# Low-part products of the key and value projections over 128 rows of the latents instead of 64

### What does this kernel compute?

```python
kv_latent = x @ w_kv_down                                  # 256 -> 64
k_c = (kv_latent @ w_kv_up_k).reshape(b, s, HEADS, HEAD_DIM)
v_c = (kv_latent @ w_kv_up_v).reshape(b, s, HEADS, HEAD_DIM)
...
scores = jnp.einsum('bqhd,bkhd->bhqk', q, k) * scale
attn = jax.nn.softmax(scores, axis=-1)
out = jnp.einsum('bhqk,bkhd->bqhd', attn, v_c).reshape(b, s, HEADS * HEAD_DIM)
return out @ w_out
```

### What was edited?

Both low-part products of the key and value projections contract over all 128 rows of `wb_lo` and `kv` instead of the first 64. The sum so gains the term low x low.

```diff
                 elif name[0] == "k":
                     wait(pe, kv_lo_done, k.b + 2)
                     cols = slice(n * P, (n + 1) * P)
-                    last = product(ps[:, bank, :], [(wb_hi[:, 0, cols], kv[:, :]), (wb_lo[0:LAT, 0, cols], kv[0:LAT, :])], 2)
+                    last = product(ps[:, bank, :], [(wb_hi[:, 0, cols], kv[:, :]), (wb_lo[:, 0, cols], kv[:, :])], 2)
                 elif name[0] == "v":
                     for i in range(2):
                         tokens = slice((2 * n + i) * P, (2 * n + i + 1) * P)
                         last = product(ps[:, bank, i * D:(i + 1) * D],
-                                       [(kv[:, tokens], wb_hi[:, 1, :]), (kv[0:LAT, tokens], wb_lo[0:LAT, 1, :])], 2)
+                                       [(kv[:, tokens], wb_hi[:, 1, :]), (kv[:, tokens], wb_lo[:, 1, :])], 2)
```

### Where does the old version spend its time?

The page is one execution under the profiler, slowest core; times in us unless marked ns, Lnnn a source line. Parts: engine busy times, 40 slices in busy tenths (PEclk is TensorE's granted clock), DMA queues, the critical chain, the costliest instruction groups (busy, mean ns, idle before and its releaser), DMA issues.

```text
span 855.7 us, 12423 instructions
## 1 busy us (share of the span) xinstructions
PE 811.5 (95%) x4324; PEld 549.2 (64%) x4324; DVE 524.8 (61%) x923; ACT 457.0 (53%) x853; POOL 406.2 (47%) x306
## 2 busy tenths in 40 slices
PE   2778999999999999999999999999999999999997
PEld 2435555565565565565555554457898988989887
DVE  2476777877867777777777767477334343343332
ACT  1205677767767767767767767664133242242321
POOL 7573555465466366366366474137414234133211
PEclk9957999999999999999999999999999999999999
DMA  5295364464454554544644647200001001001010
GB/s 176 37 157 116 54 98 59 80 83 64 77 78 63 83 72 66 88 66 70 87 62 71 89 58 148 91 20 20 31 1 31 30 1 31 0 31 31 0 32 25
DMA packets 40529, 52.99 MB, mean 62 GB/s; under 512 B 12360, under 2 KB 23880, under 8 KB 40480
## 3 DMA queue, kind: packets, MB, share of 16 engines
q1 hardware_dynamic: 40224, 52.11, 35.6%
q10 hardware_dynamic: 256, 0.26, 0.2%
HBM read 16.39 MB, written 4.47 MB: 24 GB/s over the span
## 4 chain that ended last, share of the span: by engine, by line
PE 80%; DMA 7%; ACT 6%; DVE 3%; POOL 2%; issue 2%; SPq 0%; ACTq 0%; POOLq 0%; DVEq 0%
PE ps L478 30%; PE ps L590 13%; PE ps L504 12%; PE ps L582 11%; PE ps L650 11%; DMA stack<-neg_max 6%; ACT probs L714 3%; PE ps L484 1%; POOL stack L1032 1%; PE ps L541 1%; ACT h_hi L673 1%; DMA w_raw<-w2t 1%; ACT h_raw L668 1%; ACT neg_max L745 1%; ACT pv_sb L678 1%
## 5 line engine op out<-in xcount | busy, mean ns | idle before, releaser
L916 DVE TENSOR_REDUCE maxima<-ps 128x1 f32<-128x512 f32 x512 | 320.0, 682 | 101.6 <-PE ps L582 99.4
L714 ACT ACTIVATE probs<-ps 128x512 f32<-128x512 f32 x512 | 273.0, 608 | 122.0 <-PE ps L590 121.8
L590 PE MATMUL ps<-stack 113*128 113x512 f32 x512 | 217.4, 428 | 9.9 <-DMA stack<-neg_max 8.6
L582 PE MATMUL ps<-stack 112*128 112x512 f32 x512 | 208.9, 415 | 1.3 <-DVE maxima L916 1.3
L590 PEld LDWEIGHTS ps<-stack 113*128 113x128 f32 x512 | 96.7, 190 | 142.1 <-ACT probs L714 68.4
L504 PE MATMUL ps<-probs,v_ones 128*32 128x512 f32 x1024 | 136.4, 605 | 0.0
L764 ACT ACTIVATE silu_sb<-ps 128x512 f32<-128x512 f32 x64 | 38.3, 598 | 164.0 <-PE ps L478 164.0
L1041 POOL CAST stack<-rope_rows 48x4096 fp32r<-48x4096 f32 x32 | 115.7, 3619 | 13.2 <-DMA rope_rows<-r_hi 9.6
L582 PEld LDWEIGHTS ps<-stack 112*128 112x128 f32 x512 | 99.9, 196 | 24.2 <-DVE maxima L916 7.4
L957 DVE TENSOR_TENSOR hid<-ps,silu_sb 128x512 f32<-128x512 f32 x64 | 44.2, 690 | 93.3 <-PE ps L478 86.7
L1012 POOL TENSOR_TENSOR h_lo<-h_raw,h_hi 128x512 fp32r<-128x512 f32 x32 | 40.9, 1288 | 95.7 <-ACT h_hi L673 95.4
(11 more groups left out here) (109 smaller groups left out, 1028.5 us busy)
## 6 DMA issues: line engine op xcount, KB each, us to landing
stack<-parts SPq DMA_DIRECT2D x96, 256.0 KB, 7.5
x<-x_in SPq DMA_DIRECT2D x8, 512.0 KB, 10.7
attn<-pv_sb SPq DMA_DIRECT2D x32, 128.0 KB
inv<-inv_dram SPq DMA_DIRECT2D x16, 256.0 KB
out<-x SPq DMA_DIRECT2D x7, 512.0 KB, 3.1
gate_now<-gates_dram SPq DMA_DIRECT2D x16, 128.0 KB, 4.3
wmod_sb<-wmod SPq DMA_DIRECT2D x1, 1024.0 KB, 10.0
rope_rows<-r_hi SPq DMA_DIRECT2D x32, 32.0 KB, 2.0
```

Source lines behind the costliest of these rows:

```text
L582: nc.tensor.matmul(ps[:, MAXB + max_turn[at], :], stack[mg][0:MROW, j, 0, qt * P:(qt + 1) * P], stack[mg][0:MROW, j, 1, :], start=True, st ...
L590: nc.tensor.matmul(ps[:, SCB + sc_turn[at], :], stack[g][0:MROW + 1, j, 1, kt * P:(kt + 1) * P], stack[g][0:MROW + 1, j, 0, :], start=True ...
L714: nc.scalar.activation(probs[:, s % 2, j, :], ps[:, SCB + sc_turn[J * s + j], :], ACT.Exp, scale=SCALE).then_inc(exp_done, 1)
L916: nc.vector.tensor_reduce(out=maxima[mg % 2][:, qt, j:j + 1], in_=ps[:, MAXB + max_turn[at], :], axis=AX.X, op=ALU.max).then_inc(max_free, 1)
```

### What were the times without the change?

| what | value |
|---|---|
| time, median of 3 runs | 860.49 us (860.36 to 860.83) |
| the profiled execution: time, span | 857.46 us, 855.7 us |
| TensorE products (PE) | 811.5 us busy, 95% |
| VectorE (DVE) / ScalarE (ACT) / GpSimd (POOL) | 61% / 53% / 47% busy |
| PE on the chain that ended last | 80% of the span; DMA stack<-neg_max 6% |
| idle time of PE before L590 until DMA stack<-neg_max | 8.6 us in all |
| PE busy in 40 slices, in tenths | 2778999999999999999999999999999999999997 |
| granted clock of TensorE from 124 us on, by stretches | 1.00 |
| 64-row products: `kv,wb_lo` 512 columns / `wb_lo,kv` 256 columns | x16, mean 511 ns / x32, mean 394 ns |
| 128-row products: `kv,wb_hi` 512 columns / `wb_hi,kv` 256 columns | x16, mean 430 ns / x32, mean 344 ns |

### Did it help?

Faster: a run takes 1.8% less time than it did.

| | median | lowest to highest | ratio to the kernel before |
|---|---|---|---|
| before | 860.66 us | 860.36 to 862.63 us | |
| after | 845.39 us | 844.64 to 845.96 us | 0.9819 (0.9800 to 0.9839) |

The profiled execution of after took 845.96 us, with a span of 844.2 us. The spans of the two profiled executions differ by 855.7 - 844.2 = 11.5 us, which is less than the medians do.

The account below looks back on a forecast made before the run. TensorE was taken to bound the attention stage, about 62 to 560 us. Seven sequences at 1.56 us save 10.9 us, a small part of a possible 4.1 us comes back: 850.3 us, range 847.5 to 854.5 us.

Parts of the forecast that it names:

- price of a single change: In the key and value tasks: each change between 64 and 128 rows costs about 0.1 us, which the change removes.
- Seven bodies at 1.56 us each, 10.9 us: Full attention stage: two key tasks at 0.20 us and two value tasks at 0.58 us saved in each of seven sequences.
- A part coming back through the maxima's transfer: Third group's maxima, v0 before their scores: if the transfer always limits, 4.1 us lost, about 853.7 us; a small part expected.
- The first sequence counted nothing: Projection of the first of eight sequences: it runs beside loads and waits, so no gain is counted for it.
- The strongest way to a slower kernel: Attention stage: granted clock falls from 1.00 to 0.97, 498 us take 15 us longer, time 865 us; slower given 0.03.

### Why was the forecast right in kind and too small?

**What gave the time: no more changes between 64 and 128 rows.** The forecast compared the tasks with others whose products all have 128 rows, and took 0.20 us for a key task and 0.58 us for a value task. That was right: the key task went from 0.75 to 0.56 us, the value task from 1.14 to 0.57 us. Its price of a single change, about 0.1 us, was too low by half, which did not touch the sums. In the value task before, the products started 0.21, 0.31, 0.31 and 0.31 us apart, and after 0.12, 0.12, 0.12 and 0.21 us: three changes of rows at 0.19 us each. With 64 rows kept and only the order inside the value task turned round, so that its two products of 64 rows stand together and two changes are left, the task took 0.96 us, twice 0.19 us above the 0.57 us. The second of the two short products lasted 0.28 us, as one of 128 rows does, where products behind a change lasted 0.38 us. So it is the change that costs, not the short product. The Trainium skill (TensorEngine Tiling (Array Packing), Key Properties: "Mode switching requires drain") says that changing the tiling mode drains TensorE. If a product over 64 rows among products over 128 counts as such a change, the trace agrees, with the 0.19 us.

**Seven bodies at 1.56 us each, 10.9 us: right in the full bodies, a little less at the ends.** ScalarE splits the latents of each sequence, and the starts of these splits mark the bodies. From the split of sequence 2 to that of sequence 7, five bodies, before took 315.6 and 315.9 us in two traces and after 308.0 and 308.9 us: 7.3 us, or 1.46 us each. The body ahead of them gave 0.5 us (60.3 against 59.8 us, means of two) and what follows them 1.3 us (397.2 against 396.0 us), not 1.56 us each. The 1.3 us lie in the attention's end, which took 107.9 and 108.8 us before and 106.9 and 107.1 us after; the feed-forward part behind it took 288.2 or 289.7 us with either kernel. In all 9.1 us. With 128 rows in these seven bodies alone the kernel took 8.7 us less (ratio 0.9903, interval 0.9872 to 0.9935).

**A part coming back through the maxima's transfer: as guessed, but not where.** The forecast left 0.7 us for it, and named the third group of heads, since the first value task lies between that group's maxima and its scores. There TensorE waits in no full body of after. The body ahead of the five lost 1.0 us of its 1.56 us, and there after has two waits that before has not, in its timeline of PE:

```profile
112.14 0.50 PE L590 MATMUL ps<-stack 113*128 113x512 f32 x1 [0.30 <-DMA stack<-neg_max]
126.36 0.51 PE L590 MATMUL ps<-stack 113*128 113x512 f32 x1 [0.74 <-DMA stack<-neg_max]
```

They belong to the fourth group and to the first group of the next body (0.30 and 0.38 us in the second trace of after). No key or value task lies between those transposes and their scores, so it is the transfer that comes later against TensorE there. Two kernels that keep 64 rows in this body have the second wait too (0.56 us with 128 rows in the first body alone, 0.51 us with the order turned round), so it isn't shown that the shorter tasks bring it; what delays the transfer was not tried.

**The first sequence counted nothing: this step failed.** "Beside loads and waits" was taken to mean that nothing of it lies on the path. From its first key task to the split of sequence 1, before took 49.28 and 49.15 us, after 46.55 and 46.41 us, and a kernel with 128 rows in the first body alone 46.50 us: 2.7 us. Two traces that reach that first task at the same time, 33.05 us before and 33.03 us after, give 2.6 us for this stretch. The times of that kernel are less clear: 1.7 us less by the ratio, with an interval that just reaches zero. The last value task of the sequence alone gave 1.0 us (1.87 to 0.86 us), because TensorE runs at half clock there, 1.2 GHz, and each change costs more. At the second key task the opposite happens: TensorE arrives earlier and waits 6.9 us instead of 5.4 us for the same `parts`, which VectorE writes. About 1 us of the 2.7 lies behind the last value task, where the granted clock of after is 1.00 from 60 to 64 us and 0.87 from 68 to 72 us, and that of before 0.50 up to 72 us. That the clock gives most of the 2.7 us was tried on the kernel before, with idle products in TensorE's waits: half the clock for 13 us less, as much as in after, and only 0.9 us gained in the same stretch. From 60 to 64 us the clock was 0.55 in that trial, though, so how the 1 us behind the task divides between the clock and the changes stays open.

**The sum.** 9.1 us of the later bodies and 2.7 us of the first make 11.8 us. Counted so, the forecast would have been 848.7 us, inside its range; the measured 845.39 us lies 3.3 us lower still, and a second timing gave 847.16 us. The traces of before and after differ by 13.1 us (means of two spans each, 856.2 and 843.05 us); the 1.3 us between lie ahead of the first key task, where both kernels do the same. The times differ by 15.3 us, or by 13.0 us (ratio 0.9849, interval 0.9808 to 0.9890) when both were timed again. The range of 847.5 to 854.5 us was too narrow for that: it allowed nothing for the first body, and it rested on one trace of before, while the executions of before spread from 854.6 to 864.1 us. The 1.2 to 3.5 us between 11.8 us and the measured times aren't explained. They may have to do with the clock at the start: over whole executions the mean granted clock was 0.982 to 0.987 in after and 0.972 to 0.982 in before. What this difference is worth in time isn't shown.

**The strongest way to a slower kernel,** a granted clock of 0.97 in the attention stage, didn't happen: from 124 to 496 us it is 1.00 in after. It fell once later in that stage, to 0.80 from 508 to 516 us (0.79 in the second trace), where TensorE had waited 1.8 us for the maxima. The kernel that keeps 64 rows and turns the order round shows 0.79 in its last body too, so this isn't tied to the 128 rows.

### What carries over to other kernels?

A product over fewer rows than its neighbours saved nothing on TensorE here: 64 and 128 rows of 256 columns both lasted 0.28 us where nothing changed. Each change of the number of rows between 64 and 128 cost about 0.2 us at a granted clock of 1.00 and 0.3 us at 0.50. Padding the operand to 128 rows takes all the changes away (1.14 to 0.57 us for the value task), and putting the short products side by side takes some (to 0.96 us). Price it from start to start against a task in the same trace that has no change, and count it in each part of the program, the start too, where the clock may be lower. One profiled execution lay 3 to 4 us off the median of its kernel here, so a range is drawn around the times, not around the trace.

### What did the runs show that was not expected?

- The price of a change depends on the clock. With two changes left inside it, a value task took 0.96 us at a granted clock of 1.00 and 1.45 us at 0.50, where it took 0.57 and 0.86 us without a change: 0.19 us and 0.30 us for each.
- A change shows at two places: about half of its price ahead of the changed product and half ahead of the one behind it (0.21 and 0.22 us from start to start instead of 0.12 us, at a granted clock of 1.00), even where that next one has the same rows.
- 12 and 7 products put into TensorE's waits raised the granted clock between 40 and 76 us of the span (1.00 instead of 0.50 from 44 to 48 us, and from 64 to 68 us), and the kernel gained 1.7 us by its ratio (interval 3.6 us to none), 3.3 us by the medians and 0.9 us in the stretch of its trace from the first key task to the next split: the second key task waits for `parts` there, whatever the clock.
- In all three traces with 128 rows in the first body its first key task starts at 31.76 to 33.03 us, in the five with 64 rows at 33.05 to 35.85 us, though nothing ahead of it differs. In these traces products of 512 columns ahead of it start at two distances, 0.43 and 0.23 us, so the clock rises at different times; the granted clock of the page still shows 1.00 for both. One trace of either kind has the same distances and the same start, 33.05 and 33.03 us. Whether the rest is chance is open.
